# A graph network of four layers on one core: ScalarE's order in the second layer's attention turned round

**Profiler page.** The page is one execution under the profiler, slowest core; times in us unless marked ns, Lnnn a source line. Parts: engine busy times, 40 slices in busy tenths (PEclk is TensorE's granted clock), DMA queues, the critical chain, the costliest instruction groups (busy, mean ns, idle before and its releaser), DMA issues. The chain is left out here.

```text
span 1986.8 us, 20282 instructions
## 1 busy us (share of the span) xinstructions
PE 1559.0 (78%) x6828; PEld 636.4 (32%) x6828; DVE 1497.7 (75%) x1758; ACT 1227.0 (62%) x1406; POOL 206.6 (10%) x100
## 2 busy tenths in 40 slices
PE   5998658776678885787887877849838969999985
PEld 4664323332232223222222222224333333333332
DVE  4335359989659997999999999960389957888873
ACT  6656656664469993888898889840208934444432
POOL 0000068866200000000000000020000000000000
PEclk9999889999889997999999999968959969999998
DMA  8006312212222220443454444410003425555531
GB/s 326 38 1 239 138 49 65 68 61 74 76 86 85 85 85 33 158 150 128 157 169 150 148 134 163 135 54 1 0 23 148 170 85 169 170 169 165 168 113 43
DMA packets 74335, 222.49 MB, mean 112 GB/s; under 512 B 10020, under 2 KB 14255, under 8 KB 70383
## 3 DMA queue, kind: packets, MB, share of 16 engines
q1 hardware_dynamic: 74230, 221.18, 32.9%
HBM read 184.26 MB, written 36.90 MB: 111 GB/s over the span
## 5 line engine op out<-in xcount | busy, mean ns | idle before, releaser
L1434 ACT ACTIVATE l_E<-l_ps 128x1024 f32<-128x1024 f32 x256 | 253.0, 1012 | 33.3 <-PE l_ps L1383 32.4
L1428 ACT ACTIVATE l_ps<-l_X,l_ad 128x1024 f32<-128x1024 f32 x171 | 191.2, 1118 | 37.7 <-DVE l_X L1455 26.2
L2052 PE MATMUL l_acc<-l_W,l_hW 128*128 128x512 f32 x384 | 187.2, 610 | 12.9 <-DVE l_W L2192 6.4
L935 DVE TENSOR_TENSOR_SCAN l_hs<-l_dA,l_state,l_dBu 128x512 f32<-128x512 f32 x128 | 156.8, 1267 | 52.9 <-POOL l_dBu L679 39.4
L1380 PE MATMUL l_ps<-l_rows,ident_b 128*128 128x512 bf16 x512 | 161.2, 398 | 39.7 <-DMA l_BT<-adj_masks 22.3
L2141 ACT ACTIVATE l_U<-l_ps,l_e 128x1024 f32<-128x1024 f32 x96 | 106.8, 1113 | 138.4 <-PE l_ps L2041 138.4
L1394 PE MATMUL l_acc<-l_E,l_V 128*32 128x512 f32 x1024 | 141.2, 624 | 62.0 <-ACT l_E L1434 39.0
L1226 ACT ACTIVATE l_t<-l_masked,l_ad 128x1024 bf16<-128x1024 f32 x180 | 181.1, 1259 | 0.0
L2192 DVE TENSOR_TENSOR l_W<-l_U,adjT 128x1024 f32<-128x1024 f32 x96 | 117.5, 1224 | 63.0 <-ACT l_U L2141 62.6
L1455 DVE SCALAR_TENSOR_TENSOR l_X<-adjT,w_L_eW,l_AS 128x1024 f32<-128x1024 f32 x128 | 157.2, 1278 | 5.9 <-DMA l_AS<-l_as_rows 5.4
L1383 PE MATMUL l_ps<-l_BT,ident_b 128*128 128x512 bf16 x512 | 158.8, 393 | 0.0
(11 more groups left out here) (321 smaller groups left out, 2534.6 us busy)
## 6 DMA issues: line engine op xcount, KB each, us to landing
l_BT<-adj_masks SPq DMA_DIRECT2D x128, 512.0 KB, 3.3
l_mk<-l_masks SPq DMA_DIRECT2D x96, 512.0 KB, 3.6
adjT<-in_adjT SPq DMA_DIRECT2D x16, 1024.0 KB, 5.5
l_bc<-l_b_rows SPq DMA_DIRECT2D x64, 256.0 KB, 3.1
adj_bf<-l_adj_b SPq DMA_DIRECT2D x32, 256.0 KB, 2.0
adj_masks<-l_mask SPq DMA_DIRECT2D x16, 512.0 KB, 2.9
l_masks<-l_neg SPq DMA_DIRECT2D x16, 512.0 KB, 2.8
l_masks<-l_BT SPq DMA_DIRECT2D x16, 512.0 KB, 3.7
```

The source lines that it names most:

```text
L935: v.tensor_tensor_scan(hs[:, g % HR, cb, :], dA[:, (CB * g + cb) % AR, :], dBu[:, g % 2, cb, :], state[:, g % DS, cb:cb + 1], ALU.mult, AL ...
L1428: act.activation(ps[:, g % PR, :, :].rearrange("p q c -> p (q c)"), X[:, g % XR, :], ACT.Prelu, bias=ad[:, jb, h:h + 1], alpha=0.2).then_i ...
L1434: act.activation(E[:, g % ER, :], ps[:, g % PR, :, :].rearrange("p q c -> p (q c)"), ACT.Exp).then_inc(s_e, 1)
L2052: mm = pe.matmul(acc[:, q, :], hW[:, jb, :], W[:, g % 2, ds(q * CH, CH)], start=jb == 0, stop=jb == NB - 1, skip_group_check=True)
```

**Starting point.**

| what | us |
|---|---|
| median of three runs | 1989.39 |
| lowest and highest | 1988.77, 1990.62 |
| the profiled execution's own time | 1988.56 |
| its span in the trace | 1986.8 |
| PE, DVE, ACT busy in the whole span | 1559.0, 1497.7, 1227.0 |
| PE, DVE, ACT busy from 800 to 1297 us (497 us) | 401.5, 474.9, 432.8 |

**Computes.**

```python
h = (x @ W.T).reshape(n, H, D)
a_src = jnp.einsum('nhd,hd->nh', h, attn_src)
a_dst = jnp.einsum('nhd,hd->nh', h, attn_dst)
attn = a_src[:, None, :] + a_dst[None, :, :]
attn = attn + adj_matrix[:, :, None] * edge_W[:, 0] + edge_b
attn = jnp.where((adj_matrix > 0)[:, :, None], attn, -jnp.inf)
attn = jnp.where(attn >= 0, attn, ALPHA * attn)
attn = jax.nn.softmax(attn, axis=1)
h_out = jnp.einsum('ijh,jhd->ihd', attn, h).reshape(n, H * D)
```

**Modification.** In ScalarE's loop the exponential of unit g now comes ahead of the leaky ReLU of unit g + 2. Nothing else is touched; the two leaky ReLUs ahead of the loop stay.

```diff
@@ -1436,9 +1436,9 @@
                 leaky(0)
                 leaky(1)
                 for g in range(NU):
+                    exps(g)
                     if g + 2 < NU:
                         leaky(g + 2)
-                    exps(g)
 
             @block.vector
             def _(v):
```

**Estimate beforehand.** The prediction took VectorE to bound the second layer's attention at 5.57 us a cycle, unchanged. Some 4 us lost at head boundaries less some 1.5 us back gave 1989.4 + 2.5, about 1992 us, between 1982 and 2004.

**Outcome.** The kernel needs nearly the same time, 0.21% more.

| what | before | after |
|---|---|---|
| median of 20 runs each, us | 1987.72 | 1991.08 |
| lowest and highest, us | 1980.62, 1993.05 | 1986.17, 1997.51 |
| the profiled execution's own time, us | 1988.56 | 1992.93 |
| its span in the trace, us | 1986.8 | 1991.2 |

The ratio of the times is 1.0021, with a 95% interval of 1.0011 to 1.0031: the turned order is slower by 2.2 to 6.2 us. The 20 runs before include the three of the first table.

A forecast was written before the change was run, and what follows sets the result against it.

The forecast's parts named there:

- VectorE sets the pace and the steady cycle does not move: Second layer's attention: VectorE's cycle for three units stays at 5.57 us, so the steady part keeps its time.
- 0.30 us to spare: Steady cycle: ScalarE needs 5.27 us for three exponentials and two leaky ReLUs, against VectorE's 5.57 us.
- new waiting for the mask additions: Steady cycle: ScalarE's last exponential waits for four TensorE matmuls, 1.04 us against one exponential of 1.01 us; 0.15 to 0.25 us.
- more than 0.30 us would make it the bound: Steady cycle: a longer wait makes ScalarE the bound, at some 8 us per 0.1 us over 85 cycles.
- the loss falls by logits that wait for the leaky ReLU behind the held-up exponential: Behind head boundaries: ScalarE sits in the late exponential with one leaky ReLU undone; logits three units on wait.
- the forecast 1.0 to 1.5 us: Head boundaries: added loss at each of about three of seven, from logits waiting for ScalarE's leaky ReLU.
- 4 us of loss at three of seven boundaries: Head boundaries: 1.0 to 1.5 us more at about three of seven, some 4 us in all.
- 1.5 us back where later stalls go: Attention: some 1.5 us regained as later stalls go, set against the 4 us of loss.
- The chances: Whole kernel: faster by over 0.2% 0.18, within 0.2% 0.45, slower by over 0.2% 0.37.
- The way to the other side: Head boundaries: earlier exponentials remove say 10 of 14.6 us of VectorE's leaky ReLU waits; time ends near 1979 us.

**Why the prediction was right, and where its sum was off.**

The main cause: the change made the kernel 0.21% slower (0.11 to 0.31%; 1991.08 us against 1987.72) because a leaky ReLU of ScalarE, which now stands behind an exponential, comes late wherever TensorE holds that exponential up, above all at a new head, where TensorE waits for VectorE's copy of the last head's sums. VectorE's logits then wait for it: 11.6 us in 8 waits, against 0.4 us before. What the order gave back, fewer waits of VectorE's leaky ReLU for an exponential (14.6 to 5.5 us), was less than that. With a fourth logits buffer beside the new order those 11.6 us were gone and the kernel ran at 0.9987 (0.9978 to 0.9995) of the time before; the old order with four buffers ran at 1.0002 (0.9987 to 1.0017).

Point by point:

- That VectorE sets the pace and the steady cycle does not move was right: VectorE's cycle is 5.57 us before and after. Some sizes under it were wrong. The prediction left ScalarE 0.30 us to spare in a cycle, gave it 0.15 to 0.25 us of new waiting for the mask additions, and said that more than 0.30 us would make it the bound. In 40 us of the steady part after the change ScalarE waited 11 times for masks, 4.2 us in all, some 0.58 us a cycle, and it did not become the bound. The wait that was meant, of the exponential right behind a leaky ReLU of ScalarE, was 0.17 to 0.19 us in five cycles and 0.7 us in two, where TensorE weighs first; the others are for the masks of VectorE's own units. They fit because ScalarE had more to spare: its instructions overlap, so it was busy for 5.0 to 5.1 us of a cycle, not 5.27. Its idle time from 805 to 1295 us rose by 10.5 us only (63.0 to 73.5 us), although its waiting for masks rose from 29.4 to 73.2 us. With the old order put back at one place a head and the new one left everywhere else, ScalarE still waited 68.5 us for masks, and the ratio fell from 1.0021 to 1.0006 (0.9995 to 1.0016).
- That the loss falls by logits that wait for the leaky ReLU behind the held-up exponential was right, and the fourth buffer showed it. That such waits come behind the head boundaries was right too: all but 0.26 us of the 11.6 us. They came at all seven; a loss near the forecast 1.0 to 1.5 us came at two (0.9 and 1.2 us), not at about three.
- The size: the forecast was 4 us of loss at three of seven boundaries, 1.5 us back where later stalls go, 2.5 us in all. The 20 runs say 2.2 to 6.2 us. The sum held, its terms did not, so its closeness is partly luck. In the two traces VectorE's waits for ScalarE grew by 2.1 us (15.0 to 17.1): from the first boundary to the seventh by 0.9, 0.05, 0.15, 0.4, 1.2, -0.4 and -0.5 us, and by 0.26 us near the attention's start. At the second and fifth, where the logits wait 3.6 us each, the wait took the place of one of 2.97 and 0.60 us and one of 2.45 us. The later stalls that were to come back did not all go: three of 0.5 to 0.9 us, 2.0 us together, turned into three waits of 0.4 to 0.9 us for a leaky ReLU, 1.8 us together. The wait near the start was not in the sum: TensorE was granted 0.53 of its clock there (800 to 805 us), and in the kernel with one place put back it was 1.02 us. Nor are these terms the order's alone. TensorE's weighing behind the copy of the sums took 2.0 us more over the seven boundaries in the trace after (13.1 us against 11.0), with nearly the same pauses ahead of it (22.2 us against 21.8), by the clock that it was granted in these two executions.
- The chances: 0.45 was given to a time within 0.2% and 0.37 to one slower by more. The measured 0.21% (0.11 to 0.31%) lies on that border and decides for neither. The forecast of 1992 us also starts from 1989.4 us, the median of three runs, where 20 runs have 1987.72.
- The way to the other side, that earlier exponentials take away 10 of the 14.6 us, came true in its first half: 9.1 us of those waits went. They came back at the logits, with 11.2 us, and with the ring of three buffers that is where the way ended.

Left open: the trace of the change puts 2.2 us into the attention, the lower end of the interval, and the clock of the two executions may have a part in it. The program with the old order and the new one at that one place gave 1.0012 (0.9999 to 1.0025), which tells neither half from the whole. So how the loss divides between the boundaries and the other places where an exponential is held up is not settled.

**What to carry to other kernels.**

When two kinds of work share an in-order engine, ask for each of them who waits on it and how many buffers lie between; putting one first takes slack from the other, and the loss shows on the engine that sets the pace, where the ring is shallow, not in the idle time of the engine that was reordered. The Trainium skill's page "Perfetto Trace Analysis", section "Optimization Strategy", says that the same gap recurring on the engine that should be saturated can mean too few buffers; the trace here agrees, with such a wait behind every head boundary and 11.6 us of them that a fourth buffer took away (3.5 us came back as waits for an exponential). The first thing to look at is still what holds the work up: copying the sums one unit earlier, with the order left as it was, took the kernel from 1987.52 to 1974.93 us.

**What the runs showed of the hardware.**

The hold-up can cost more than its own length, when TensorE comes back slow. Its granted clock in two stretches around the second boundary, after the change:

```profile
...
925.60:929.70 4.10, 0.00 (x0) 0.00 (x0) 4.07 (x6) 1.93 (x2) 0.00 (x0) 0.74 0.32 120
929.70:933.00 3.30, 3.26 (x12) 0.80 (x13) 2.28 (x2) 0.00 (x0) 0.00 (x0) 0.50 0.00 0
...
```

After 4.22 us without work TensorE got 0.50, its 1.2 GHz level, and the four matmuls of a unit took from 931.61 to 933.49 us, 1.88 us; in the steady cycle (945 to 985 us) it had 1.00, its 2.4 GHz level, and the same four take 1.03 us. The Trainium skill's page "TensorE: Matmul & The Clock Gate", Part 1, gives these two rates for an idle and for a busy engine, and the two stretches agree with it.

The same pause does not always end so. Here are the third and the sixth boundary of one trace, that of the kernel before, with 2.04 us of waiting for the copy in both:

```profile
...
990.21 1.06 PE L1394 MATMUL l_acc<-l_E,l_V 128*32 128x512 f32 x8 [2.04 <-DVE l_sums L1474]
...
1178.86 1.72 PE L1394 MATMUL l_acc<-l_E,l_V 128*32 128x512 f32 x8 [2.04 <-DVE l_sums L1474]
...
```

The granted clock was 1.00 in the first (990.2 to 991.3 us) and 0.59 in the second (1178.8 to 1180.6 us); after the change the third took 1.94 us. In the trace with the old order at one place a head the eight took 1.06 us even behind 4.26 us without work. So the waits at a boundary can differ by some tenths of a us between executions without the order having a part in it.

With the copy one unit earlier (old order) TensorE was idle for only 1.28 us at the second boundary:

```profile
...
922.79 1.06 PE L1394 MATMUL l_acc<-l_E,l_V 128*32 128x512 f32 x8 [1.28 <-ACT l_E L1434]
...
```

There the clock stayed at 1.00 from 919.0 to 926.5 us, and at all seven boundaries of this trace the eight took 1.06 or 1.07 us. The mean granted clock was 0.926 over the six runs, 0.922 over the 23 of the kernel before. That is a likely part of why the earlier copy brought 12.6 us by the medians and VectorE's waits for an exponential fell to 0.2 us, where about 5 us of waits and 6 to 10 us were expected; how much of it is the clock was not tried apart.
